# Attention and a mixture of experts on one core: the context products of a pair of heads sent as one block of 32 in place of two half blocks

## The chip, the cores and the metric

The kernel runs on one core of a Trainium2 chip. Its engines run their own lists of instructions in order and wait for one another through semaphores: TensorE multiplies (PE, its weight loads PEld), VectorE (DVE) and ScalarE (ACT) work on whole rows, GpSimd (POOL) here dispatches and gathers tokens, and SyncE (SP) issues transfers. The metric is the time of one execution in microseconds (us); the kernel before takes 1198.55 us, the median of 3 runs (1198.24 to 1198.72).

## The reference

The input is 8 batches of 512 tokens with 128 features. Everything is in float32.

```python
xn = layernorm(x)                                   # x: (8, 512, 128)
q, k, v = (xn @ W).reshape(8, 512, 16, 64)          # 16 heads of 64 features, for Wq, Wk, Wv
scores = einsum('bqhd,bkhd->bhqk', q, k) / 8 + position_bias      # 512 x 512 for each head
probs  = softmax(scores)
ctx    = einsum('bhqk,bkhd->bqhd', probs, v)        # the context products
attn   = ctx.reshape(8, 512, 1024) @ Wo
shared = gelu(xn @ ws1 + bs1) @ ws2 + bs2
gates  = the three largest of softmax(xn @ Wr + br), over 31 experts
routed = sum over experts of gate * (gelu(xn @ We1 + Be1) @ We2 + Be2)
out    = x + attn + shared + routed + xn
```

## The kernel before, in words

**Stages.** A prologue (to about 110 us) normalises the tokens, computes the shared part and the routing. Then comes attention for the first two batches (the early stage), while GpSimd sends tokens to their experts; then the experts (about 350 to 430 us); then attention for the other six batches, while GpSimd collects the experts' results. In the early stage the code of the two batches stands one after the other; of the six late batches the middle four share the code of a loop.

**A pair of heads.** Attention takes the 16 heads of a batch in 8 pairs (`hp`, called pair 0 to 7 here), and each pair in 8 steps (`k` = 0 to 7). A step is one head's scores for 128 queries against all 512 keys. The order of the work around it is written out by hand: each engine has a function `attend` with the same loop over steps, and in it conditions on `k` that say what else is issued there.

**TensorE's list in a step.** First the score product, in two passes (lines 1033 and 1034). At `k` 1 and 5 the context products of the pair before, half of them each time (`attend_half`, line 997). Then four transpositions of the probabilities of three steps earlier (`turn_probs`, line 977; `TURN_LAG` is 3): the last probabilities of a pair are so transposed in steps 0 to 2 of the next. Then, by step: at 0 the product with Wo of the pair two before (`mix`, lines 1006 and 1007), at 2 four transpositions of the sums' reciprocals (`turn_shares`, line 984), at 3 the projection of the next pair's keys, at 4 or 7 in some pairs that of values, at 6 the queries of the pair after next (three passes each, lines 941 to 943). The transposition of the next batch's tokens is in step 4 of pair 6, and the output's transposition of the batch before in step 3 of pair 1.

**VectorE's list in a step.** Line 560 adds the bias to the scores and takes the row's minimum of the negated scores (the shift; line 559 clears its cell). Then, by step: at 0 the reciprocal of the sums of the pair before (line 507) and its spreading (512), at 1 two low parts of the queries (490), at 2 and 3 two casts of queries each (497, 498), at 5 the copy of projected values where there is one (540), and two low parts of the keys (502), at 7 the scaling of the context of the pair before (518).

**ScalarE's list in a step.** Line 793 takes the exponential and the row's sum, in which the sum is read out by an instruction of its own. Line 769 then copies the transposed probabilities of three steps earlier out of their bank (the gather). By step: at 2 a copy of the spread shares (775), at 3 and 4 a copy of the keys each (762), at 6 a scaled copy of the queries (757).

**What waits for what.** Scores have two banks: score `m` waits for the shift of `m` - 2. Probabilities lie in a ring of 4: the shift of `m` waits for the transposition of `m` - 4. Transposed probabilities have two banks: the transposition of `m` waits for the exponential of `m` and the gather of `m` - 2. The gathers fill two halves of `pT`; a half block waits for the four gathers of its half, its first half also for the values and for the earlier context to be scaled. The next pair's first gather into a half waits for the half block that read it. The reciprocal waits for the last exponential of its pair, the scaling for both half blocks, `mix` for the scaling. The semaphore `attended` counts half blocks.

**Ends of a stage.** The first pair of a stage has no pair before it, and so no context products within its steps. `close_phase` sends the last three transpositions, then `mix`, then both half blocks of the last pair one behind the other.

Of the kernel before, what the change touches and what calls it, by code (L numbers as in the profile page):

```python
# [18 lines left out]
B, S, D = 8, 512, 128  # L19
H, DH = 16, 64  # L20
HP = H // 2
QT = S // P
# [21 lines left out]
EARLY = 2  # L44
FREE = 8
PAIR = 2 * QT
HALF = PAIR // 2
RING = 4
TURN_LAG = 3


def attention_moe(nc, x, Wq, Wk, Wv, Wo, table, ws1, bs1, ws2, bs2, expert_rows, Be2, Wr, br, onehot, out):
    ctx = ExitStack()
    with ctx:
# [166 lines left out]
        def cnt(n):  # L221

            return n + FREE
# [13 lines left out]

        TOKENS_AT = 6 * PAIR + 4

        def half_of(a):  # L240

            return slice(a * DH, (a + 1) * DH)
# [108 lines left out]
        def _(pool):  # L351
# [62 lines left out]
            pool.wait_ge(experts_loaded, 32)  # L414
            pool.wait_ge(attended, cnt(2 * EARLY * HP))
            pool.wait_ge(map_ready, 1)
# [54 lines left out]
        def _(dve):  # L471
# [42 lines left out]
            def context(p, parity):  # L514
                dve.wait_ge(attended, cnt(2 * (p + 1)))
                dve.wait_ge(mixed, cnt(p - 1))
                dve.wait_ge(shares_ready, cnt(p + 1))
                w.tensor_tensor(ctxT[:, parity, :], ctx_bank[:, :], shares[:, :], ALU.mult).then_inc(ctx_ready, 1)  # L518
# [17 lines left out]
            def copy_values(i, j):  # L536
                _, bank_no, t, half = V_PLAN[j]
                dve.wait_ge(v_projected, cnt(V_COUNT * i + j + 1))
                dve.wait_ge(attended, cnt(2 * HP * i - (0 if half else HP)))
                w.tensor_copy(v[half][:, t, :], proj_bank[bank_no][:, :]).then_inc(v_ready, 1)  # L540
# [205 lines left out]
        def _(act):  # L746
# [17 lines left out]
            def gather_turned(i, m):  # L764
                half, n, (a, qt) = m // HALF, SCORES * i + m, where(m)
                act.wait_ge(turned, cnt(n + 1))
                if m % HALF == 0:
                    act.wait_ge(attended, cnt(2 * HP * i + half - 1))
                a_.copy(pT[:, half % 2, a, :, m % 2 * P:(m % 2 + 1) * P],  # L769
                        turn_bank[m % 2][:, :].rearrange("p (k q) -> p k q", k=QT)).then_inc(pT_ready, 1)  # L770
# [39 lines left out]
            def close_phase(i, early=False):  # L810
                if early:
                    act.wait_ge(attended, cnt(2 * HP * (EARLY - 1) + HP))
                    act.dma_start(experts[:, LATE_EXPERTS:, :], expert_rows[:, LATE_EXPERTS:, :]).then_inc(experts_loaded, 16)
# [78 lines left out]
        def _(pe):  # L892
# [93 lines left out]

            def attend_half(i, hp, part):
                p = HP * i + hp
                pe.wait_ge(pT_ready, cnt(PAIR * p + HALF * (part + 1)))
                if part == 0:  # L990
                    pe.wait_ge(ctx_ready, cnt(p))
                    pe.wait_ge(v_ready, cnt(V_COUNT * i + (4 if hp < HP // 2 else V_COUNT)))
                rows = slice(part * S // 2, (part + 1) * S // 2)
                for kt in range(QT):
                    for a in range(2):
                        h = 2 * hp + a
                        last = T.matmul(ctx_bank[half_of(a), rows], v[h * 2 // H][:, kt, h % (H // 2) * DH:(h % (H // 2) + 1) * DH], pT[:, part, a, kt, :],  # L997
                                        start=kt == 0, stop=kt == QT - 1)
                last.then_inc(attended, 1)
# [21 lines left out]
            def attend(i, first, last, early=False):  # L1021
                next_values = not last and not (early and not first)
                for m in range(SCORES):
# [11 lines left out]

                    if k in (1, 5) and follows:
                        attend_half(i if hp > 0 else i - 1, (hp - 1) % HP, k // 4)
                    if m >= TURN_LAG:
# [27 lines left out]
            def close_phase(i, last):  # L1066
# [3 lines left out]
                mix(i, HP - 2)  # L1070
                for part in range(2):
                    attend_half(i, HP - 1, part)
                mix(i, HP - 1)
# [104 lines left out]
```

## Time and profile before

| What | Value |
|---|---|
| Median of 3 runs | 1198.55 us |
| The profiled execution | 1199.29 us, its span 1197.8 us |
| PE busy in the span | 1104.5 us (92%), 6969 instructions |
| DVE, ACT busy | 892.2 us (74%), 866.6 us (72%) |
| POOL busy | 316.9 us (26%) |
| Mean granted clock of TensorE | 0.974 of full |
| Context products (line 997) | 2048, 251.7 us busy in all, 389 ns of one |
| Chain that ended last | PE 77%, DVE 9%, issue 5%, ACT 3% |

The busy times are unions: products of TensorE overlap one another, so the 389 ns of one product are not its price in a row of products. The share of an engine is an average over prologue, attention and experts; in the stretches with attention all three of PE, DVE and ACT are busier than it says. The chain that ended last is followed back from the last instruction, so the engine with the largest share of it is the one that sets the end.

### The profile page before, as it was taken

The page shows a single profiled execution, that of the slowest core. Times are in us where ns is not written, and L with a number is a line of the kernel's source. Part 1 is how long each engine was busy: PE and PEld are TensorE (multiplying, and loading weights), DVE is VectorE, ACT ScalarE, POOL GpSimd, SP SyncE. Part 2 cuts the span into 40 slices and gives each one's busy share as a digit, 9 for nine tenths or more (in the row PEclk, how much of TensorE's full clock was granted, in tenths as well). Part 3 has the DMA queues.
Part 4 walks back from the last instruction along what each step waited for, and adds up shares of the span by engine and source line. Part 5 has one row for each costly group of instructions (what it writes and reads, how often), then busy time and mean ns, then how long its engine had stood idle before and what let it go on. Part 6 is the DMA issues. An engine that isn't in the chain of part 4 may idle for free.

```text
span 1197.8 us, 24243 instructions
## 1 busy us (share of the span) xinstructions
PE 1104.5 (92%) x6969; PEld 788.5 (66%) x6969; DVE 892.2 (74%) x2751; ACT 866.6 (72%) x2003; POOL 316.9 (26%) x356
## 2 busy tenths in 40 slices
PE   4728999999979989999999999999999999999997
PEld 2415676767658975666776666766676667767764
DVE  7897777877755558887877777777777787777773
ACT  2525788778856657777878767886788778887885
POOL 1330654654001137772240006000600051002000
PEclk9868999999999989999999999999999999999999
DMA  5937111112047741110010002000200020000000
GB/s 163 323 120 269 50 49 45 62 57 63 1 177 210 212 126 49 48 49 19 21 53 2 2 22 54 2 1 3 67 8 1 4 58 17 2 1 21 2 1 10
DMA packets 68100, 73.15 MB, mean 61 GB/s; under 512 B 6465, under 2 KB 55904, under 8 KB 67712
## 3 DMA queue, kind: packets, MB, share of 16 engines
q1 hardware_dynamic: 39392, 38.10, 10.0%
q0 software_dynamic: 8224, 19.41, 5.6%
q10 hardware_dynamic: 20352, 14.04, 3.6%
q8 instruction: 63, 1.03, 0.4%
q14 instruction: 69, 0.57, 0.2%
HBM read 41.60 MB, written 29.93 MB: 60 GB/s over the span
## 4 chain that ended last, share of the span: by engine, by line
PE 77%; DVE 9%; issue 5%; ACT 3%; DVEq 3%; DMA 2%; SPq 1%; ACTq 0%
PE bank L997 20%; PE bank L977 18%; PE bank L1033 9%; PE bank L1034 9%; PE bank L1007 5%; PE bank L941 4%; PE bank L943 3%; PE bank L942 3%; PE bank L984 2%; DVEq L723 2%; DVE ctxT L518 2%; DVE arena L731 1%; DVE q_high L498 1%; ACT arena L793 1%; ACT arena L769 1%
## 5 line engine op out<-in xcount | busy, mean ns | idle before, releaser
L793 ACT ACTIVATE arena<-arena,zmin 128x512 f32<-128x512 f32 x512 | 371.4, 725 | 154.6 <-DVE zmin L560 150.6
L560 DVE CUSTOM_DVE_ANT_0 arena<-bank,strip 128x512 f32<-128x512 f32 x512 | 350.5, 688 | 110.8 <-issue 101.0
L769 ACT COPY arena<-bank 128x512 f32<-128x512 f32 x512 | 294.5, 576 | 62.5 <-PE bank L977 59.3
L977 PE MATMUL bank<-mirror,arena 128*128 128x128 f32 x2048 | 314.9, 277 | 10.9 <-ACT arena L769 10.9
L977 PEld LDWEIGHTS bank<-mirror,arena 128*128 128x128 f32 x2048 | 240.8, 141 | 120.3 <-ACT arena L793 39.8
L1033 PE MATMUL bank<-keys,q_high 128*128 128x512 f32 x512 | 251.1, 490 | 12.8 <-DVE zmin L560 6.6
L997 PE MATMUL bank<-arena 128*64 128x256 f32 x2048 | 251.7, 389 | 0.2 <-DVE arena L540 0.2
L997 PEld LDWEIGHTS bank<-arena 128*64 128x64 f32 x2048 | 137.3, 138 | 104.3 <-issue 40.7
L1034 PE MATMUL bank<-keys,q_low 128*128 128x512 f32 x512 | 204.5, 399 | 0.0
L446 POOL TENSOR_TENSOR rest<-xr,xin 128x512 f32<-128x512 f32 x8 | 10.2, 1277 | 436.6 <-DVE o L534 436.5
L1033 PEld LDWEIGHTS bank<-keys,q_high 128*128 128x128 f32 x512 | 98.1, 192 | 40.9 <-issue 25.1
L1034 PEld LDWEIGHTS bank<-keys,q_low 128*128 128x128 f32 x512 | 98.8, 193 | 23.1 <-issue 14.9
L409 POOL DMA_INDIRECT expert_slots<-xr,slot_b x96 | 94.1, 980 | 54.5 <-issue 32.1
L442 POOL DMA_INDIRECT picked<-expert_outputs,slot_b x96 | 93.2, 971 | 33.5 <-issue 26.8
L793 ACT ACTIVATION_READ_ACCUMULATOR arena<-arena,zmin 128x1 f32 x512 | 97.9, 191 | 0.0
L502 DVE TENSOR_TENSOR keys<-bank,keys 64x512 fp32r<-64x512 f32 x128 | 88.1, 688 | 10.9 <-ACT keys L762 7.2
L490 DVE SCALAR_TENSOR_TENSOR q_low<-bank,q_own 64x512 fp32r<-64x512 f32 x128 | 87.8, 686 | 2.8 <-ACT q_own L757 1.9
L559 DVE MEMSET zmin<- 128x1 f32 x512 | 30.2, 59 | 77.2 <-PE bank L1034 73.5
L762 ACT CAST keys<-bank 64x512 fp32r<-64x512 f32 x128 | 74.5, 582 | 2.2 <-PE bank L943 0.7
L1007 PE MATMUL bank<-ctxT,wo 128*128 128x512 f32 x128 | 70.7, 634 | 3.2 <-DVE ctxT L518 1.6
L498 DVE CAST q_high<-q_own 64x512 fp32r<-64x512 f32 x128 | 62.3, 487 | 1.7
L497 DVE CAST q_high<-q_own 64x512 fp32r<-64x512 f32 x128 | 59.4, 464 | 2.1
(179 smaller groups left out, 1308.6 us busy)
## 6 DMA issues: line engine op xcount, KB each, us to landing
expert_slots<-picked SPq DMA_DIRECT2D x16, 512.0 KB, 5.1
picked<-expert_slots SPq DMA_DIRECT2D x32, 256.0 KB, 3.0
expert_outputs<-arena ACTq DMA_DIRECT2D x32, 256.0 KB, 3.2
strip<-bias_by_position SPq DMA_DIRECT2D x16, 448.0 KB, 5.9
xr<-normalised POOLq DMA_DIRECT2D x16, 256.0 KB, 3.3
arena<-in_expert_rows_dram ACTq DMA_DIRECT2D x1, 2698.5 KB, 8.7
arena<-_attn_hidden_states_dram SPq DMA_DIRECT2D x8, 256.0 KB, 4.5
normalised<-arena SPq DMA_DIRECT2D x2, 1024.0 KB, 5.8
```

What stands on the lines that cost most here:

```text
L409: g.indirect_dma_start(out=slots_dram[:, :], out_offset=bass.IndirectOffsetOnAxis(ap=slot_b[:, t, k:k + 1], axis=0), in_=xr[:, t, :], in_o ...
L442: g.indirect_dma_start(out=picked[:, t, k, :], out_offset=None, in_=expert_dram[:, :], in_offset=bass.IndirectOffsetOnAxis(ap=slot_b[:, t, ...
L490: last = w.scalar_tensor_tensor(reversed_rows(q_low[own, parity, a, :]), tiles(proj_bank[0][own, :]), -SCALE, reversed_rows(q_own[own, :]. ...
L502: w.tensor_tensor(keys[half_of(1 - a), parity, a, :], proj_bank[1][half_of(a), :], keys[half_of(a), parity, a, :].bitcast(F32), ALU.subtra ...
L560: w.tensor_tensor_reduce(out=probs[:, m % RING, :], in0=score_bank[m % 2][:, :], in1=strip[:, u, (QT - 1 - qt) * P:(QT - 1 - qt) * P + S], ...
L769: a_.copy(pT[:, half % 2, a, :, m % 2 * P:(m % 2 + 1) * P], turn_bank[m % 2][:, :].rearrange("p (k q) -> p k q", k=QT)).then_inc(pT_ready, 1)
L793: a_.activation(tile, tile, ACT.Exp, bias=zmin[:, k:k + 1], scale=-1.0, accum_out=psums[:, parity, qt, a:a + 1]).then_inc(exped, 1)
L977: last = T.transpose(turn_bank[m % 2][:, kt * P:(kt + 1) * P], probs[:, m % RING, kt * P:(kt + 1) * P], mirror[:, :])
L997: last = T.matmul(ctx_bank[half_of(a), rows], v[h * 2 // H][:, kt, h % (H // 2) * DH:(h % (H // 2) + 1) * DH], pT[:, part, a, kt, :], star ...
L1007: T.matmul(att_bank[:, :], wo[:, hp, :], ctxT[:, hp % 2, :], start=False, stop=hp == HP - 1).then_inc(mixed, 1)
L1033: T.matmul(score_bank[m % 2][:, :], q_high[:, parity, a, rows], keys[:, parity, a, :], start=True, stop=False)
L1034: T.matmul(score_bank[m % 2][:, :], q_low[:, parity, a, rows], keys[:, parity, a, :], start=False, stop=True).then_inc(scored, 1)
```

## The change

The context products of a pair now stand in one block of 32 at step 3 of the next pair, behind its fourth score product (`BURST = TURN_LAG`), where 16 stood at step 1 and 16 at step 5. `attend_pair` takes the place of `attend_half`: it waits once, for all eight gathers of the pair, for the context before to be scaled and for the values, sends the products of both halves, and adds one to `attended` where each half added one. All waits on `attended` count pairs instead of halves: GpSimd's before the experts, VectorE's for the scaling and for the values' buffers, ScalarE's before the closing transfer. ScalarE's gather waits for it at the first step of a pair only, in place of the first step of each half. In `close_phase` one call stands where two stood. Products, operands and their number are the same.

```diff
--- before.py
+++ after.py
@@ -236,6 +236,7 @@
             return V_BEFORE + sum(V_PLAN[j][0] <= (hp, k) for j in range(0 if next_values else V_BEFORE, V_COUNT))
 
         TOKENS_AT = 6 * PAIR + 4
+        BURST = TURN_LAG
 
         def half_of(a):
 
@@ -412,7 +413,7 @@
                 cleared()
 
             pool.wait_ge(experts_loaded, 32)
-            pool.wait_ge(attended, cnt(2 * EARLY * HP))
+            pool.wait_ge(attended, cnt(EARLY * HP))
             pool.wait_ge(map_ready, 1)
 
             def step(g, s, k):
@@ -512,7 +513,7 @@
                 w.tensor_copy(spread, rsum[:, parity, :, :].unsqueeze(3).broadcast_to([P, QT, 2, DH])).then_inc(spread_ready, 1)
 
             def context(p, parity):
-                dve.wait_ge(attended, cnt(2 * (p + 1)))
+                dve.wait_ge(attended, cnt(p + 1))
                 dve.wait_ge(mixed, cnt(p - 1))
                 dve.wait_ge(shares_ready, cnt(p + 1))
                 w.tensor_tensor(ctxT[:, parity, :], ctx_bank[:, :], shares[:, :], ALU.mult).then_inc(ctx_ready, 1)
@@ -536,7 +537,7 @@
             def copy_values(i, j):
                 _, bank_no, t, half = V_PLAN[j]
                 dve.wait_ge(v_projected, cnt(V_COUNT * i + j + 1))
-                dve.wait_ge(attended, cnt(2 * HP * i - (0 if half else HP)))
+                dve.wait_ge(attended, cnt(HP * i - (0 if half else HP // 2)))
                 w.tensor_copy(v[half][:, t, :], proj_bank[bank_no][:, :]).then_inc(v_ready, 1)
 
             def first_queries(p):
@@ -764,8 +765,8 @@
             def gather_turned(i, m):
                 half, n, (a, qt) = m // HALF, SCORES * i + m, where(m)
                 act.wait_ge(turned, cnt(n + 1))
-                if m % HALF == 0:
-                    act.wait_ge(attended, cnt(2 * HP * i + half - 1))
+                if m % PAIR == 0:
+                    act.wait_ge(attended, cnt(HP * i + m // PAIR))
                 a_.copy(pT[:, half % 2, a, :, m % 2 * P:(m % 2 + 1) * P],
                         turn_bank[m % 2][:, :].rearrange("p (k q) -> p k q", k=QT)).then_inc(pT_ready, 1)
 
@@ -809,7 +810,7 @@
 
             def close_phase(i, early=False):
                 if early:
-                    act.wait_ge(attended, cnt(2 * HP * (EARLY - 1) + HP))
+                    act.wait_ge(attended, cnt(HP * (EARLY - 1) + HP // 2))
                     act.dma_start(experts[:, LATE_EXPERTS:, :], expert_rows[:, LATE_EXPERTS:, :]).then_inc(experts_loaded, 16)
                 for m in range(SCORES - TURN_LAG, SCORES):
                     gather_turned(i, m)
@@ -984,18 +985,18 @@
                     last = T.transpose(proj_bank[0][:, t * P:(t + 1) * P], spread[:, t, :, :].rearrange("p a d -> p (a d)"), mirror[:, :])
                 last.then_inc(shares_turned, 1)
 
-            def attend_half(i, hp, part):
+            def attend_pair(i, hp):
                 p = HP * i + hp
-                pe.wait_ge(pT_ready, cnt(PAIR * p + HALF * (part + 1)))
-                if part == 0:
-                    pe.wait_ge(ctx_ready, cnt(p))
-                    pe.wait_ge(v_ready, cnt(V_COUNT * i + (4 if hp < HP // 2 else V_COUNT)))
-                rows = slice(part * S // 2, (part + 1) * S // 2)
-                for kt in range(QT):
-                    for a in range(2):
-                        h = 2 * hp + a
-                        last = T.matmul(ctx_bank[half_of(a), rows], v[h * 2 // H][:, kt, h % (H // 2) * DH:(h % (H // 2) + 1) * DH], pT[:, part, a, kt, :],
-                                        start=kt == 0, stop=kt == QT - 1)
+                pe.wait_ge(pT_ready, cnt(PAIR * (p + 1)))
+                pe.wait_ge(ctx_ready, cnt(p))
+                pe.wait_ge(v_ready, cnt(V_COUNT * i + (4 if hp < HP // 2 else V_COUNT)))
+                for part in range(2):
+                    rows = slice(part * S // 2, (part + 1) * S // 2)
+                    for kt in range(QT):
+                        for a in range(2):
+                            h = 2 * hp + a
+                            last = T.matmul(ctx_bank[half_of(a), rows], v[h * 2 // H][:, kt, h % (H // 2) * DH:(h % (H // 2) + 1) * DH], pT[:, part, a, kt, :],
+                                            start=kt == 0, stop=kt == QT - 1)
                 last.then_inc(attended, 1)
 
             def mix(i, hp):
@@ -1033,8 +1034,8 @@
                     T.matmul(score_bank[m % 2][:, :], q_high[:, parity, a, rows], keys[:, parity, a, :], start=True, stop=False)
                     T.matmul(score_bank[m % 2][:, :], q_low[:, parity, a, rows], keys[:, parity, a, :], start=False, stop=True).then_inc(scored, 1)
 
-                    if k in (1, 5) and follows:
-                        attend_half(i if hp > 0 else i - 1, (hp - 1) % HP, k // 4)
+                    if k == BURST and follows:
+                        attend_pair(i if hp > 0 else i - 1, (hp - 1) % HP)
                     if m >= TURN_LAG:
                         turn_probs(i, m - TURN_LAG)
                     elif not first:
@@ -1068,8 +1069,7 @@
                     turn_probs(i, m)
                 turn_shares(HP * (i + 1) - 1, HP * (i + 1) + (0 if last else 2))
                 mix(i, HP - 2)
-                for part in range(2):
-                    attend_half(i, HP - 1, part)
+                attend_pair(i, HP - 1)
                 mix(i, HP - 1)
                 turn_output(i)
```

## Rows read from the trace of the kernel before

**Rows 1.** Busy time by stretch: start:end, us, then engines, PEclk, DMA share, GB/s.

```profile
1140.00:1170.00 30.00, 29.87 (x194) 20.86 (x192) 23.32 (x76) 25.16 (x59) 0.00 (x0) 1.00 0.00 1
```

**Rows 2.** Chain of waits, 755 to 840: start, length, what.

```profile
756.32 1.88 PE bank L997 x16
...
771.29 1.88 PE bank L997 x16
...
785.59 1.88 PE bank L997 x16
...
801.54 1.88 PE bank L997 x16
...
819.82 2.68 PE bank L997 x16
...
835.96 1.88 PE bank L997 x16
```

**Rows 3.** Timeline of TensorE about 1148 to 1161: start, length, engine, line, instruction.

```profile
1148.14 0.40 PE L1034 MATMUL bank<-keys,q_low 128*128 128x512 f32 x1
1148.38 0.60 PE L977 MATMUL bank<-mirror,arena 128*128 128x128 f32 x4
1148.73 0.47 PE L941 MATMUL bank<-xnT,wk 128*128 128x512 f32 x1
...
1149.50 0.40 PE L1033 MATMUL bank<-keys,q_high 128*128 128x512 f32 x1
...
1156.97 1.13 PE L1007 MATMUL bank<-ctxT,wo 128*128 128x512 f32 x2
...
1158.17 0.40 PE L1034 MATMUL bank<-keys,q_low 128*128 128x512 f32 x1
1158.50 1.95 PE L997 MATMUL bank<-arena 128*64 128x256 f32 x16
1160.38 0.66 PE L977 MATMUL bank<-mirror,arena 128*128 128x128 f32 x4
1160.79 0.47 PE L1033 MATMUL bank<-keys,q_high 128*128 128x512 f32 x1
```

**Rows 4.** The same view of the closing phase.

```profile
1187.41 3.67 PE L997 MATMUL bank<-arena 128*64 128x256 f32 x32
```

**Rows 5.** Timeline of ScalarE in the same pair as rows 3.

```profile
1148.07 0.72 ACT L793 ACTIVATE arena<-arena,zmin 128x512 f32<-128x512 f32 x1 [0.72 <-DVE zmin L560]
...
1148.79 0.56 ACT L769 COPY arena<-bank 128x512 f32<-128x512 f32 x1
1149.26 0.58 ACT L775 COPY shares<-bank 128x512 f32<-128x512 f32 x1
...
1156.52 0.72 ACT L793 ACTIVATE arena<-arena,zmin 128x512 f32<-128x512 f32 x1
1157.13 0.20 ACT L793 ACTIVATION_READ_ACCUMULATOR arena<-arena,zmin 128x1 f32 x1
```

**Rows 6.** Timeline of VectorE in the same pair.

```profile
1147.34 0.69 DVE L560 CUSTOM_DVE_ANT_0 arena<-bank,strip 128x512 f32<-128x512 f32 x1
...
1156.85 0.69 DVE L560 CUSTOM_DVE_ANT_0 arena<-bank,strip 128x512 f32<-128x512 f32 x1
...
1157.46 0.20 DVE L507 RECIPROCAL rsum<-psums 128x8 f32<-128x8 f32 x1
1157.69 0.43 DVE L512 COPY arena<-rsum 128x512 f32<-128x512 f32 x1
...
1159.22 1.39 DVE L490 SCALAR_TENSOR_TENSOR q_low<-bank,q_own 64x512 fp32r<-64x512 f32 x2
```

**Rows 7.** Busy time by stretch, behind the seam of two batches.

```profile
819.00:822.00 3.00, 3.00 (x16) 1.49 (x17) 2.42 (x6) 1.28 (x3) 0.00 (x0) 0.60 0.00 0
```

**Rows 8.** Groups of instructions in 440 to 560, then in 1030 to 1150.

```profile
L498 DVE CAST q_high<-q_own 64x512 fp32r<-64x512 f32 x14 | 13.6, 968 | 0.2
...
L498 DVE CAST q_high<-q_own 64x512 fp32r<-64x512 f32 x15 | 6.3, 423 | 0.2
```

## The prediction

> **What bounds the kernel now.** I read the busy time by stretch first, then the chain of waits, then the instructions of one pair of heads on each engine. In a late stretch TensorE is busy 29.87 of 30 us at the full clock of 2.4 GHz (PEclk 1.00), ScalarE 25.16 and VectorE 23.32 [rows 1]. The chain of waits agrees: its pieces are nearly all TensorE's, and the first half block of each pair stands in it at regular distances [rows 2]. So TensorE sets the pace, but ScalarE has only 16% to spare and VectorE 22%. What the reader should ask is whether these two can live with a longer stretch in which TensorE sends them nothing.
>
> From the starts of the first half blocks, one pair takes 14.97 us with a value projection in it (756.32 to 771.29), 14.30 without (771.29 to 785.59), 15.95 with the next tokens (785.59 to 801.54), 18.28 across the seam of two batches of the loop and 16.14 after it [rows 2].
>
> **What the change saves on TensorE.** A half block of 16 takes 1.88 us until the next transposition starts (1158.50 to 1160.38). It begins 0.33 us after the start of the score's second pass (1158.17), where a transposition follows 0.24 after it (1148.14 to 1148.38), and the transposition behind it takes 0.41 to what follows (1160.38 to 1160.79) against 0.35 (1148.38 to 1148.73) [rows 3]. Where 32 products already stand together, in the closing phase, they show 3.67 us busy against 1.95 for 16 [rows 3, 4], so the second 16 cost 1.72. A block of 32 then costs 1.88 + 1.72 = 3.60, and the saving is 1.88 - 1.72 = 0.16 and one entry and exit, 0.09 + 0.06: 0.31 us for a pair.
>
> The Trainium skill (TensorEngine Tiling (Array Packing), Tiling Modes, Key Properties) says that a change of the array's tiling drains TensorE, and the products with 64 columns stand between ones with 128; by it the 0.31 us is two drains fewer. That would be the whole effect if TensorE went on setting the pace, and it is my first rival; the rows above give its size without the page.
>
> **What the change adds: a wait, and a drought.** Call the eight score products of a pair 0 to 7, the next pair's 0' to 7'. The last gather of a pair (ScalarE's copy of transposed probabilities) is issued behind exponential 2' of the next pair. The first half block, at score 1', needed only four gathers, long done; the second, at score 5', stood far behind the last. The new block at score 3' needs all eight. In the trace the last gather runs from 1148.79 to 1149.35 [rows 5], while TensorE has put out score 3' by 1148.38 [rows 3]: 0.97 us late already. And the half block that stood at score 1' no longer gives the others time to get there.
>
> While the block runs, ScalarE has only a share copy and exponential 3' to do, VectorE only shift 3' and four casts; gather 0' and shift 4' wait for TensorE's work behind the block. Both are done well before it ends, so every pair starts from the same point, and the period is a closed loop that can be added up. All waits are those in the code; times count from the start of the block.
>
> TensorE: transposition 0 starts at 3.60, the key product at 4.01 and score 4 at 4.78, since transposition to product is 0.35 (0.41 here) and a product of three passes 0.77 (1148.73 to 1149.50) [rows 3]. Score 4's second pass follows 0.23 later and ends 0.40 after that: 5.41. With 0.1 for the signal VectorE's shift 4 starts at 5.5.
>
> ScalarE: a shift is complete 0.69 after its start, the exponential follows 0.04 later (1147.34 to 1148.07), a gather 0.72 after the exponential starts, the next instruction 0.47 after the gather (1148.79 to 1149.26) [rows 5, 6], and I take the same behind its other copies. So exponential 4 starts at 6.23, gather 1 at 6.95, the second key copy at 7.42, done at 8.00; exponential 5 at 7.89, gather 2 at 8.61.
>
> VectorE: shift 5 at 6.36 (score 5 comes 0.9 after score 4); the first low key after it, the second only when the second key copy is there, 8.03 to 8.72; shift 6 at 8.82. ScalarE: exponential 6 at 9.55, gather 3 at 10.27, query copy at 10.73, exponential 7 at 11.20, its sum out at 12.01 (1156.52 to 1157.13, and 0.20) [rows 5]. VectorE has by then done shift 7, the context scaling and shift 0' and waits for that sum. The reciprocal starts at 12.05 and the spreading is over 0.66 later (1157.46 to 1158.12) [rows 6], at 12.7.
>
> TensorE meanwhile: transposition 5 needs gather 3 (10.9), the output product follows at 11.36, and score 1''s second pass 1.20 later (1156.97 to 1158.17) [rows 3], over at 12.96. So shift 1' starts at 13.0, the two low queries at 13.6 (shift to follower 0.61, the pair of them 1.39) [rows 6], shift 2' at 15.1, exponential 2' at 15.83, the last gather from 16.55 to 17.11. The next block starts at 17.15: **17.15 us against 14.30, 2.85 more**, for a pair without a value projection. TensorE's own work in it is 14.30 - 0.31 = 14.0.
>
> With a value projection at score 4, score 5 comes 0.77 later and VectorE copies the values (0.7, as its other instructions of this size) ahead of the low keys; the wait for the key copy vanishes, shift 6 starts at 9.9, and all behind it is 1.05 later: 18.2 against 14.97, 3.25 more. The pair with the next tokens has a copy on ScalarE and a subtraction on VectorE (0.7) there, and the queries wait for both: shift 6 at about 10.75, 19.1 against 15.95, 3.15 more. In the pair behind the first of a batch, output work adds on both sides; I take 3.25. The two pairs about the seam: a stop of some 2 us at the loop's end is in the 18.28; I put 19.7 and 18.9 (0.7 for the output's sum on VectorE) against 18.28 and 16.14, together 4.2 more. The early stage is unrolled and has no such stop; there I take 3.25 for each of the two, 6.5.
>
> **The sum.** There are 62 blocks inside the pairs, with 60 periods between them. Pairs 1 to 7 of a batch: 3.25 x 4 + 2.85 + 3.15 = 19.0; eight batches: 152. Seams: five late ones at 4.2, one early at 6.5: 27.5. The ends of the two stages: a first block that starts late and a closing that follows later, each between -0.31 and 3.25 as for a pair; I take the middle, 3 in all. A credit: in 440 to 560 one cast of the queries takes 0.97 us on average where a quiet stretch shows 0.42 [rows 8], 14 x 0.55 = 8 us; it now lies beside the block, and I credit 7. Sum: 152 + 27.5 + 3 - 7 = 176. The profiled execution took 1199.29 with a span of 1197.8, 0.74 over the median of 1198.55. So 1199.3 + 176 = 1375, by the median a little under. The two closing blocks were unbroken before too.
>
> Bounds of the unknown. The new wait's price is bounded below by minus 0.31 a pair (never reached) and above by 3.25, the loop. The nearest row, the 0.97 us lateness, is a wait in a pair whose half blocks are still where they were, so I take the loop.
>
> **The rivals.**
> *TensorE keeps the pace.* If the last gather arrives in time because the others run ahead, 62 x 0.31 = 19 us go: 1180. It decides from the point where the last gather ends before score 3' does. For it: 29.87 of 30 us [rows 1]. Against it: 1149.35 against 1148.38. 5%; and 3% that it and a small wait cancel: 1199.
> *Only the wait.* VectorE and ScalarE catch up and each block waits 0.97: 62 x (0.97 - 0.31) = 41: 1240. Against it: during the block VectorE has some 2.4 us of work, so it loses over 4 us. 8%.
> *A shorter loop.* If the links through the key copy and through exponential 7 don't bind, VectorE alone remains: shift 5 at 6.36, low keys to 7.0 + 1.4, five shifts, scaling, 0.66 and low queries to shift 2' at 13.8, block at 15.9: 1.6 more a pair, 60 x 1.6 - 7 = 89: 1288. 17%.
> *The clock falls too.* After the stop at a seam the granted clock is 0.60 in the stretch 819 to 822, between its two levels of 1.2 and 2.4 GHz [rows 7], and the half block takes 2.68 there [rows 2]. If the gaps of the new loop, together near 3 us a pair but none over 1.2, brought this into one pair in four, 15 x 2 us more: 1405. Against it: no gap as long as the seam's. 9%.
> The skill (TensorE: Matmul & The Clock Gate, HAM oscillation) warns that idle gaps between bursts of matmuls bring the lower clock back, again and again; by it this rival would be the rule. The trace agrees for the seam alone [rows 7].
> *The loop as added up*: 58%, its own range 1340 to 1400.
>
> **How the numbers follow.** The forecast is 1375. The range takes in the shorter loop and the lower clock and leaves out most of the first two rivals: 1265 to 1415. No change is within 0.2%, about what a measurement here can tell: 3%; faster 5%; slower 92%.
>
> **What would show it.** In the changed profile: 32 products in one piece of some 3.7 us; ahead of each, TensorE idle for near 1 us, put down to the gather (L769); behind it VectorE's shift waiting some 4 us for a score; the reciprocal waiting for exponential 7; block to block 17.2, 18.2 and 19; TensorE busy near 24 to 25 of 30 us, clock 1.00. If blocks follow each other every 14.0 us, or if the gather is no longer named ahead of them, the prediction is wrong.

## The result and the profile after

The changed kernel takes 1403.66 us (median of 4 runs, 1400.35 to 1405.84) against 1198.39 (1197.97 to 1198.72) for the kernel before: the ratio is 1.1711 [1.1687, 1.1734], 205 us more. The forecast was 1375 us. The profiled execution took 1400.35 us, with a span of 1398.9 at a mean granted clock of 0.971; the span has grown by 201.1 us. Lines 239 to 1070 of the kernel before stand one further down in the changed one.

In the chain that ended last TensorE's share falls from 77% to 48%, and those of VectorE, ScalarE and "issue" (time in which an engine waited for nothing that the profile shows) grow:

```profile
PE 48%; issue 20%; DVE 18%; ACT 9%; DVEq 3%; SPq 1%; DMA 1%; ACTq 0%
```

The view of busy time by stretch, late in the attention (start:end, us, then PE, PEld, DVE, ACT, POOL, PEclk, DMA share, GB/s), answers to [rows 1]: TensorE is busy for 25.84 of 30 us in place of 29.87, and VectorE and ScalarE are less busy too. When all three engines have spare time, look for a circle of waits.

```profile
1150.00:1180.00 30.00, 25.84 (x164) 17.32 (x163) 17.86 (x55) 19.54 (x45) 1.33 (x2) 1.00 0.02 6
```

The circle stands in the timelines of one pair, here one without a value projection, from one block to the next (start, length, engine, line, instruction; in brackets the idle time before it and who ended it). TensorE, to be laid beside [rows 3]:

```profile
1341.96 3.67 PE L998 MATMUL bank<-arena 128*64 128x256 f32 x32 [0.98 <-ACT arena L770]
1345.57 0.66 PE L978 MATMUL bank<-mirror,arena 128*128 128x128 f32 x4
...
1346.98 0.40 PE L1035 MATMUL bank<-keys,q_low 128*128 128x512 f32 x1
...
1349.68 0.63 PE L978 MATMUL bank<-mirror,arena 128*128 128x128 f32 x4 [0.50 <-ACT arena L770]
...
1351.74 0.63 PE L978 MATMUL bank<-mirror,arena 128*128 128x128 f32 x4 [0.27 <-ACT arena L770]
...
1353.07 0.63 PE L978 MATMUL bank<-mirror,arena 128*128 128x128 f32 x4 [0.24 <-ACT arena L770]
...
1354.63 0.40 PE L1035 MATMUL bank<-keys,q_low 128*128 128x512 f32 x1
...
1357.22 0.63 PE L985 MATMUL bank<-mirror,arena 128*128 128x128 f32 x4 [0.66 <-DVE q_low L491]
...
1359.28 3.67 PE L998 MATMUL bank<-arena 128*64 128x256 f32 x32 [0.97 <-ACT arena L770]
```

ScalarE in the same pair:

```profile
1346.26 0.58 ACT L770 COPY arena<-bank 128x512 f32<-128x512 f32 x1 [3.15 <-PE bank L978]
...
1348.25 0.72 ACT L794 ACTIVATE arena<-arena,zmin 128x512 f32<-128x512 f32 x1 [0.73 <-DVE zmin L561]
...
1349.56 0.58 ACT L763 CAST keys<-bank 64x512 fp32r<-64x512 f32 x1
...
1353.32 0.72 ACT L794 ACTIVATE arena<-arena,zmin 128x512 f32<-128x512 f32 x1
...
1357.94 0.72 ACT L794 ACTIVATE arena<-arena,zmin 128x512 f32<-128x512 f32 x1 [0.85 <-DVE zmin L561]
...
1358.66 0.56 ACT L770 COPY arena<-bank 128x512 f32<-128x512 f32 x1
```

And VectorE:

```profile
1347.45 0.06 DVE L560 MEMSET zmin<- 128x1 f32 x1 [4.47 <-PE bank L1035]
1347.52 0.69 DVE L561 CUSTOM_DVE_ANT_0 arena<-bank,strip 128x512 f32<-128x512 f32 x1
...
1350.18 0.69 DVE L503 TENSOR_TENSOR keys<-bank,keys 64x512 fp32r<-64x512 f32 x1 [0.44 <-ACT keys L763]
...
1350.91 0.69 DVE L561 CUSTOM_DVE_ANT_0 arena<-bank,strip 128x512 f32<-128x512 f32 x1
...
1354.16 0.20 DVE L508 RECIPROCAL rsum<-psums 128x8 f32<-128x8 f32 x1 [0.58 <-ACT arena L794]
1354.39 0.43 DVE L513 COPY arena<-rsum 128x512 f32<-128x512 f32 x1
1355.07 0.69 DVE L561 CUSTOM_DVE_ANT_0 arena<-bank,strip 128x512 f32<-128x512 f32 x1 [0.25 <-issue]
...
1355.68 1.39 DVE L491 SCALAR_TENSOR_TENSOR q_low<-bank,q_own 64x512 fp32r<-64x512 f32 x2
...
1357.21 0.69 DVE L561 CUSTOM_DVE_ANT_0 arena<-bank,strip 128x512 f32<-128x512 f32 x1
```

Read it as a ring. During the 32 products and the work that follows them up to score 4, VectorE stands still for 4.47 us; ScalarE stands still for 3.15, up to the transposition behind the block. VectorE starts the shift of score 4 at 1347.52, and from there on every engine waits in turn for another (the brackets of 0.24 to 0.85), until the last gather, at 1358.66, lets the next block go at 1359.28. One turn takes 17.32 us, against 14.31 in the kernel before for the same kind of pair (14.30 by [rows 2]).

A wait costs TensorE more than its bracket says. Behind a score's second pass that lasts 0.40 us the next instruction starts after 0.23 if nothing holds it (1346.98 to 1347.21), and the bracket counts only from the end of the 0.40. So the five brackets, 2.64 us, are less than the 3.32 by which the turn is longer than the 14.0 us that the prediction put for TensorE's own work.

The totals of waits (waiting line, released by; us in total, times, longest) show the same over all 62 blocks. First TensorE's:

```profile
PE bank L998 <- ACT arena L770: 64.5, 62, 1.6
PE bank L978 <- ACT arena L770: 45.0, 86, 1.0
PE bank L985 <- DVE q_low L491: 40.5, 61, 1.0
```

Then those of the two engines that starve behind the block:

```profile
DVE zmin L560 <- PE bank L1035: 287.4, 69, 6.6
ACT arena L770 <- PE bank L978: 198.3, 64, 4.8
```

### The profile page after: what moved, and what is told of

Read it like the earlier page. It is cut to its first block, busy times and chain, and to the rows that moved or that the text cites. A ratio compares the mean times of both kernels' runs of the same rounds, so it can differ in the third digit from the quotient of the medians.

```text
span 1398.9 us, 24115 instructions
## 1 busy us (share of the span) xinstructions
PE 1152.1 (82%) x6969; PEld 793.3 (57%) x6969; DVE 887.5 (63%) x2751; ACT 876.2 (63%) x2003; POOL 315.8 (23%) x356
## 4 chain that ended last, share of the span: by engine, by line
PE 48%; issue 20%; DVE 18%; ACT 9%; DVEq 3%; SPq 1%; DMA 1%; ACTq 0%
PE bank L998 17%; PE bank L978 11%; ACT arena L770 5%; DVE arena L561 4%; PE bank L1008 4%; DVE q_low L491 4%; PE bank L1034 3%; PE bank L1035 3%; ACT arena L794 3%; PE bank L942 2%; DVEq L724 2%; DVE keys L503 2%; PE bank L944 2%; PE bank L943 2%; DVE zmin L561 1%
## 5 line engine op out<-in xcount | busy, mean ns | idle before, releaser
L978 PE MATMUL bank<-mirror,arena 128*128 128x128 f32 x2048 | 318.1, 278 | 46.0 <-ACT arena L770 45.0
L978 PEld LDWEIGHTS bank<-mirror,arena 128*128 128x128 f32 x2048 | 234.1, 141 | 183.2 <-ACT arena L794 78.2
L998 PE MATMUL bank<-arena 128*64 128x256 f32 x2048 | 239.9, 388 | 64.5 <-ACT arena L770 64.5
L998 PEld LDWEIGHTS bank<-arena 128*64 128x64 f32 x2048 | 144.1, 139 | 160.1 <-ACT arena L770 77.8
L985 PE MATMUL bank<-mirror,arena 128*128 128x128 f32 x256 | 40.8, 282 | 40.7 <-DVE q_low L491 40.5
L498 DVE CAST q_high<-q_own 64x512 fp32r<-64x512 f32 x128 | 58.3, 455 | 2.1
```

The source lines that it names most:

```text
L978: last = T.transpose(turn_bank[m % 2][:, kt * P:(kt + 1) * P], probs[:, m % RING, kt * P:(kt + 1) * P], mirror[:, :])
```

## The experiments

**Where the block stands, and where the halves stand.** The theory under test: what TensorE, VectorE and ScalarE do in turn is a ring, and the block is a link of it. Its rivals: the new wait for the last gather is the price; a piece of 32 products starves the others wherever it stands.

Experiment block5: the block of 32 behind score 5', in the place of the former second half, with a third half of `pT` so that gathers needn't wait for it (the lines that use the new slot, and the waits that go with it, are left out here).

```diff
-        BURST = TURN_LAG
+        BURST = 5
...
-        pT = part_of_arena(16, 2 * QT).rearrange("p (g a t q) -> p g a t q", g=2, a=2, t=QT)
+        pT = part_of_arena(12, 3 * QT).rearrange("p (g a t q) -> p g a t q", g=3, a=2, t=QT)
...
+        def slot_of_half(hp, part):
+            return 1 if part else hp % 2 * 2
...
```

> The block of 32 stays whole but stands at step 5 instead of step 3, with a third half buffer for the transposed probabilities, so that the next pair's gathers don't wait for it; all products as in the change. At step 5 the last gather is long done. Theory (closed loop: what decides is which of VectorE's and ScalarE's work still lies beside TensorE's block and which lies in line with it): low keys and value copies now lie beside the block, the two low queries at step 1 have no cover any more, and TensorE waits for them ahead of the shares' transposition by about 0.95 us a pair; less the 0.31 saved, 0.65 more than before a pair: about 1240 us. Rival 'only the wait for the gather': with the wait gone TensorE sets the pace and saves 0.31 a pair: 1180. Rival 'a block of 32 starves the others wherever it stands': about 1400.

Measured: 1231.04 us, 1.0277 [1.0253, 1.0301]. A pair takes 15.02 us without values and 15.72 with them, against 14.31 and 14.97 before. No wait stands ahead of the block; what is left is one at the transposition of the shares (TensorE's timeline, these two rows of one pair):

```profile
1163.71 3.67 PE L1002 MATMUL bank<-arena 128*64 128x256 f32 x32
...
1175.21 0.63 PE L989 MATMUL bank<-mirror,arena 128*128 128x128 f32 x4 [0.84 <-DVE q_low L495]
```

So 32 products in one piece are not the harm by themselves: two steps later, with no gather waiting for them, the change costs 33 us in place of 205.

Experiment half35: the kernel before, its first half moved from step 1 to step 3, the second still at 5.

```diff
-                    if k in (1, 5) and follows:
+                    if k in (3, 5) and follows:
```

> The kernel before with its two half blocks at steps 3 and 5 in place of 1 and 5. The one at step 3 needs the first four gathers only, so no new wait for a gather arises and no block is longer; what is gone is the half block at step 1, beside which VectorE makes the two low queries. Theory: TensorE reaches the shares' transposition at step 2 early and waits about 1 us there for the low queries: 1 us more a pair, about 1258 us. Rivals 'only the wait for the last gather' and 'the length of 32': 1198, as before.

Measured: 1254.76 us, 1.0469 [1.0441, 1.0496]; 15.32 and 16.02 us a pair. There is neither a long block nor a late gather here, and still 1.01 to 1.05 us a pair are lost, at the same wait as in block5:

```profile
1199.90 0.63 PE L984 MATMUL bank<-mirror,arena 128*128 128x128 f32 x4 [0.85 <-DVE q_low L490]
```

The half block at score 1' had been the work that TensorE did while VectorE made the two low queries. Against half35, block5 is 0.30 us a pair shorter in both kinds of pair, with the same wait (0.84 and 0.85) in each, so the 0.30 lies in TensorE's own work. The prediction put the gain of merging the halves at 0.31, and this agrees. It is no pure test of it: the first half has moved too, `pT` has a third half, and over the whole run the two differ by 24 us, 0.38 for each of the 62 blocks.

Experiment half13: the kernel before, its second half moved from step 5 to step 3, the first still at 1.

```diff
-                    if k in (1, 5) and follows:
-                        attend_half(i if hp > 0 else i - 1, (hp - 1) % HP, k // 4)
+                    if k in (1, 3) and follows:
+                        attend_half(i if hp > 0 else i - 1, (hp - 1) % HP, k // 2)
```

> The kernel before with its two half blocks at steps 1 and 3 in place of 1 and 5; the second half block so has the same wait for the last gather at the same place as the change, but the block there is half as long. Theory (closed loop): the chain from the half block at step 3 over score 4, VectorE, ScalarE and the last gather is shorter by 1.72 us, but the half block at step 1 stands in TensorE's part of it again; adding up gives 16.4 us a pair without values and about 17.4 with: 2.1 to 2.5 more than before, about 1335 us. Rival 'only the wait': 62 x 0.97 = 60 more than before, 1258. Rival 'the length of 32 is the cause': as before, 1198.

Measured: 1336.68 us, 1.1157 [1.1133, 1.1182]; 16.49 and 17.37 us a pair. The gather is late here too, ahead of a half block:

```profile
1281.07 1.95 PE L997 MATMUL bank<-arena 128*64 128x256 f32 x16 [0.89 <-ACT arena L769]
```

Moving this half alone costs 2.18 us in a pair without values, of the 3.01 that the change costs there. Its wait is 0.89 of it, so the wait can't be the whole price.

Experiment lag2: the changed kernel with transpositions and gathers one step earlier, the block still at 3.

```diff
-TURN_LAG = 3
+TURN_LAG = 2
...
-        BURST = TURN_LAG
+        BURST = 3
```

> The change (block of 32 at step 3) with probabilities transposed two steps after their scores in place of three, so that the last gather is issued at step 1 and the block no longer waits for it. Theory (closed loop): without that wait the block follows score 3 at once, but score 3 follows the shares' transposition, which waits for the low queries, which wait for the shift at step 1 as before: 16.1 to 16.2 us a pair without values in place of 17.31; about 1330 us. Rival 'only the wait': back to TensorE's pace, 1180 to 1200.

Measured: 1330.06 us, 1.1095 [1.107, 1.112]; 16.39 and 17.16 us a pair. The wait ahead of the block is gone, and 0.93 us of the 3.01 that the change costs a pair without values; the other 2.08 stay:

```profile
1275.25 3.67 PE L998 MATMUL bank<-arena 128*64 128x256 f32 x32
...
1290.62 0.63 PE L985 MATMUL bank<-mirror,arena 128*128 128x128 f32 x4 [0.66 <-DVE q_low L491]
```

The ring now closes at the shares' transposition, 0.9 us sooner. A wait that is seen shows where a ring closes, and not how much longer than the work the ring is. What the shorter lag costs by itself, in the kernel before, was not run.

**What is in the ring.** If the ring sets the pace, work on it costs its length, and work off it next to nothing. A reduction of 0.69 us on VectorE, whose result nothing uses, was put at two places of the changed kernel, and at one of them in the kernel before.

Experiment after_extra1: behind the low queries, in step 1, where VectorE is a link of the ring.

```diff
                         low_queries(p + 1, 1 - parity)
+                        w.tensor_reduce(small["var"][:, 0:1], strip[:, 0, 0:S], AX, ALU.add)
```

> The change with one more VectorE instruction in each pair at step 1, behind the two low queries: a sum over a row of 512 into a cell that nobody reads, some 0.6 us (the trace will tell its length x). Theory (closed loop): between the low queries and shift 2' the instruction stands in the chain from block to block, so its whole length is added once a pair: 62 x 0.6 = 37 us. Rival 'VectorE, at 63% of the span, has room': nothing, 1404.

Measured: 1478.92 us (1474.95 to 1490.49), 1.2387 [1.2313, 1.2462]: 75 us more than the changed kernel, twice what was expected. Undisturbed pairs take 17.91 and 18.81 us, 0.60 more, most of the operation's 0.69; over 60 periods that is 36. The other half is the clock. Its profiled span is 1473.9 us, at a mean clock of 0.948, and 26 of its 62 blocks take 5.1 to 6.6 us, mostly 5.3, in place of 3.67, where the changed kernel has 3 such blocks. VectorE's row of the added operation:

```profile
1371.08 0.69 DVE L578 TENSOR_REDUCE var<-strip 128x1 f32<-128x512 f32 x1
```

And busy time by stretch, before and in one of those blocks:

```profile
1412.00:1415.00 3.00, 1.32 (x8) 0.93 (x10) 2.90 (x10) 1.58 (x4) 0.00 (x0) 0.96 0.00 0
1415.00:1418.00 3.00, 3.00 (x16) 1.65 (x16) 0.77 (x2) 0.90 (x3) 0.00 (x0) 0.50 0.00 0
```

TensorE had been busy for 1.32 of 3 us with the wait for the gather at its end, 1.58 us there, and the block behind it runs at a granted clock of 0.50, the lower level of 1.2 GHz. The 23 such blocks more than in the changed kernel, at 1.65 us each, are 38 us; with the 36 that comes to 74 for the 75.

Experiment after_extra6: the same reduction in step 6, behind the shift, where VectorE later waits for the sum of exponential 7 anyway.

```diff
+                    if k == 6 and follows:
+                        w.tensor_reduce(small["var"][:, 0:1], strip[:, 0, 0:S], AX, ALU.add)
                     if k == 7 and follows:
```

> The change with the same VectorE instruction at step 6, behind the shift, in place of step 1. Theory (closed loop): the reciprocal behind it waits 0.58 us for exponential 7, so the instruction goes into a gap and little or nothing is added: 0 to 6 us, 1404 to 1410. Rival 'VectorE's work as a whole sets the pace': 37 us more, as at step 1.

Measured: 1403.89 us, 1.1734 [1.1689, 1.1779], against 1403.66 without it; 17.37 and 18.25 us a pair, 0.06 and 0.04 more. The same 0.68 us of work is nearly free here:

```profile
1354.40 0.68 DVE L584 TENSOR_REDUCE var<-strip 128x1 f32<-128x512 f32 x1
```

Experiment before_extra1: the edit of after_extra1 in the kernel before.

> The kernel before with the same VectorE instruction at step 1, behind the two low queries. Theory: VectorE waits 0.96 us there for score 2, which stands behind the half block; the instruction goes into that gap: 0 to 5 us, 1198 to 1203. Rival 'VectorE is as near to the limit before as after': 37 us more.

Measured: 1199.83 us, 1.0015 [0.9992, 1.0037]: no difference that can be measured. There it comes out of VectorE's idle time ahead of shift 2', of which 0.24 us is left:

```profile
1128.82 0.69 DVE L577 TENSOR_REDUCE var<-strip 128x1 f32<-128x512 f32 x1
1129.75 0.06 DVE L559 MEMSET zmin<- 128x1 f32 x1 [0.24 <-PE bank L1035]
```

The three runs together show that the spare time which VectorE had at this place before has gone.

Experiment half_products: the changed kernel with 16 products in the block, of the same shape; half of the context's sum over keys is left out.

```diff
-                    for kt in range(QT):
+                    for kt in range(QT // 2):
...
-                                            start=kt == 0, stop=kt == QT - 1)
+                                            start=kt == 0, stop=kt == QT // 2 - 1)
```

> The change with half of the context products left out: each block sums over 256 of the 512 keys, 16 products in place of 32, at the same place. Theory (closed loop): the block lies in line with everything, so all 1.72 us go from each pair: 60 x 1.72 = 103 and the ends, about 1298 us. Rival 'VectorE and ScalarE set the pace by their own work, the block lies beside it': little changes, 1380 to 1404.

Measured: 1284.93 us, 1.0734 [1.0687, 1.0781]; 15.59 and 16.48 us a pair, 1.72 to 1.73 less. That is the whole length of 16 products (1.72 by [rows 3, 4]), although TensorE had 2.6 us of idle time a pair (the five brackets of its timeline above). So TensorE's block is itself a link of the ring, and not work beside it. It came out 13 us below what was expected. The three seams inside the loop are a part of that: they take 17.69 to 17.74 us each in place of 23.03, 22.58 and 23.54, together 16 us less where three times 1.72 would be 5.

**The seams.** A seam is the passage from one batch to the next. The middle four of the late batches share the code of a loop, and at the end of a turn TensorE stops. The first instruction behind one such seam, in the kernel before and in the changed one:

```profile
816.53 0.49 PE L1033 MATMUL bank<-keys,q_high 128*128 128x512 f32 x1 [1.87 <-issue]
```

```profile
935.28 0.79 PE L1034 MATMUL bank<-keys,q_high 128*128 128x512 f32 x1 [2.99 <-issue]
```

The stop took 2.27, 1.87 and 1.86 us before and takes 2.81, 2.99 and 3.33 after. Both kernels were run with the loop written out on TensorE, VectorE and ScalarE; TensorE's part of the edit:

```diff
-            with pe.Fori(EARLY + 1, B - 1) as i:
+            for i in range(EARLY + 1, B - 1):
                 attend(i, False, False)
```

> The kernel before with the loop over the four middle late batches written out, on TensorE, VectorE and ScalarE; nothing else is changed. Theory: the three seams inside the loop lose their stop, 18.83, 18.28 and 17.46 us between first half blocks becoming 15.34 as at the seams outside it, and the slow clock behind them goes (15.99 and 16.14 becoming 15.34): about 10 us less, 1188. Rival 'the longer program stops elsewhere': 1198 or more.

> The change with the same loop written out. Theory: the three seams inside the loop take 23.03, 22.58 and 23.54 us between blocks, the two outside it 18.38 and 18.21; written out all take about 18.3: 14 us less, about 1389. Then the part of the miss that belongs to the loop's ends is 14 of the 28 us. Rival: the seams cost the same written out, 1404.

Measured: before_straight 1190.9 us, 0.9951 [0.9935, 0.9967], 0.5% faster than the kernel before and the only version here that beats both kernels; after_straight 1388.83, 1.1608 [1.1585, 1.1631]. The seams fall to 15.34 us in the first, like the seams outside the loop, and to 18.2 in the second, like its pairs with values. The profiled spans shrink by 8.5 us (1197.8 to 1189.3) and by 12.8 (1398.9 to 1386.1), so by these spans the loop's end accounts for 4 of the 201 us. By the ratios, 0.5% and 1.0% of the kernel before, it is some 6.

**A shorter ring around the late block.** Experiment block5_shares3: block5 with the shares' transposition, where it waited, one step later.

```diff
-                    if k == 2 and follows:
+                    if k == 3 and follows:
                         turn_shares(p - 1, p + (2 if pair_after else 1))
```

> The kernel with the block of 32 at step 5 and a third half buffer, with the shares' transposition moved from step 2 to step 3, behind the transposition of the probabilities there. Theory: TensorE's wait of 0.84 us for the low queries then lies behind score 3 and another transposition; what is late next is the gather of step 1 and, where values are projected, the copy of the shares: pairs without values 0.4 less, with values 0.15 less: about 1220 us. Rival 'that wait is not what block and step 5 cost': 1231 as without.

Measured: 1219.75 us, 1.0201 [1.0182, 1.0219]; 14.68 and 15.48 us a pair, 0.34 and 0.24 less than block5. The wait moves to the transposition ahead of it, for a gather:

```profile
1178.78 0.63 PE L982 MATMUL bank<-mirror,arena 128*128 128x128 f32 x4 [0.41 <-ACT arena L774]
```

With this arrangement the block of 32 stays behind the two halves by 2%.

## Why the prediction was right, and where it missed

**The ring, link by link.** The prediction added up the pair without values from the start of its block. The rows of the pair that starts at 1341.96 give, beside it:

| Link | Predicted | Measured |
|---|---|---|
| shift 4 starts | 5.5 | 5.56 |
| exponential 4 | 6.23 | 6.29 |
| second key copy | 7.42 | 7.60 |
| shift 6 | 8.82 | 8.95 |
| exponential 7 | 11.20 | 11.36 |
| reciprocal | 12.05 | 12.20 |
| shift 1' | 13.0 | 13.11 |
| shift 2' | 15.1 | 15.25 |
| exponential 2' | 15.83 | 15.98 |
| last gather | 16.55 | 16.70 |
| next block | 17.15 | 17.32 |

Each event came in the order named; the key copy came 0.18 late and the rest carried that on. One link on the list does not bind. The reciprocal waits for exponential 7, but its spreading is over at 1354.82, and shift 1' starts at 1355.07, behind score 1', whose second pass ends at 1355.03. So the ring runs over gather 3, the transposition that waits 0.24 us for it (1353.07) and the output product to score 1', and exponential 7 has some 0.2 us to spare. The prediction's own sums had the two in this order too, 12.7 against 12.96. The pairs with values take 18.21 us (+3.24, predicted +3.25), the others 17.31 (+3.00, predicted +2.85) and, with tokens, 19.37 (+3.42, predicted +3.15). The saving of 0.31 by merging fits the 0.30 between half35 and block5.

**The sum against the span.** Predicted were 175.5 us, and 201.1 came:

| Term | Predicted | Measured |
|---|---|---|
| pairs 1 to 7 of eight batches | 152 | 160.0 |
| seams | 27.5 | 42.5 |
| ends of the two stages | 3 | 8.1 |
| credit for slow casts in batch 2 | -7 | -9.5 |

*The seams* are the term that missed most. The step that failed is "five late ones at 4.2", taken from one seam of the loop: 19.7 us for the pair across the seam and 18.9 for the next one. The next one came out at 18.79. The first did not. Only three of the five seams lie inside the loop and have its stop, and there it took 22.6 to 23.5 us. Written out it takes 18.2, and the stop of 2.81 to 3.33 us comes on top of that (its growth against the kernel before is 0.5 to 1.5), and then products at a granted clock of 0.50 (782 to 788 behind the first of them). The prediction gave no working for the 19.7, which is 1.5 us over the 18.2, less than the stop alone. The two other late seams gained 6.49 and 6.24 us and behave like the early one, which gained 6.24 in all where 6.5 was predicted. So 4.2 was too small for any seam: the three inside the loop gained 7.0, 7.0 and 9.5, some 4.5 us more in all than the three outside it.

*The ends* were taken in the middle of a wide bound, and came near or over its upper end. In the early stage the first block starts 4.84 us later (111.42 to 116.26; a part of that is only its place two steps further on) and the closing adds 0.34: 5.2. In the late stage 5.07 less 2.11 make 3.0. The bound of 3.25 for a stage, one pair's loss, held in the second alone. The first blocks start about equally late; the difference is in the closing, and its cause is not shown.

*The pairs* gained 8 us over the forecast, of which the tokens and the pairs without values are some 3.4 (8 x 0.27 and 8 x 0.15) and three blocks at the lower clock some 5.

*The credit* was right in its reason. In the kernel before, the three pairs of batch 2 with long casts took some 9 us more than their like (1.4 of it a half block at a lower clock, 3.30 us at 527.43), and behind the casts TensorE waited 1.22, 1.02 and 1.92 us for a shift (L1033 at 459.90, 493.88 and 526.77). In the changed kernel the casts are still long in that batch, but they lie beside the block, and the same wait is 0.39 us at most. Line 498 of [rows 8] is line 499 here (440 to 680, which holds batch 2; line, operation, count, then busy us and mean ns):

```profile
L499 DVE CAST q_high<-q_own 64x512 fp32r<-64x512 f32 x20 | 11.6, 579 | 0.3
```

**The rivals.** *TensorE keeps the pace* fell: it has 2.6 us of idle time a pair, and blocks follow each other every 17.3 us and not every 14.0. *Only the wait* (1240) fell by lag2, which has no wait ahead of the block and takes 1330, and by half13, where the wait is 0.89 of 2.18 us. *A shorter loop* fell in the trace by one of its two conditions: the key copy does bind, as the row of line 503 shows by its bracket of 0.44. Exponential 7 does not, though line 508 waits 0.58 us for it; in its place gather 3 binds.

*The clock falls too* was put at one pair in four. It holds for three blocks of 62 in the profiled execution, all in the pair behind the first of a batch, where output work on VectorE makes the gather later. TensorE's timeline of one of them, and the stretches about it:

```profile
962.55 5.23 PE L998 MATMUL bank<-arena 128*64 128x256 f32 x32 [1.55 <-ACT arena L770]
```

```profile
960.00:963.00 3.00, 1.45 (x8) 0.86 (x10) 2.92 (x10) 1.86 (x5) 0.00 (x0) 0.89 0.25 90
963.00:966.00 3.00, 3.00 (x18) 1.80 (x16) 0.48 (x2) 0.62 (x2) 0.00 (x0) 0.54 0.34 105
```

The prediction said that no gap would be over 1.2 us; in this pair it is 1.47 to 1.56 in six of the eight batches, and the step failed there. In the other pairs it is mostly 0.98, and the blocks there take 3.67 us. The prediction also says that by the Trainium skill (TensorE: Matmul & The Clock Gate, HAM oscillation) this rival would be the rule. That goes too far: the section describes waits longer than the bursts between them, and here a wait of 0.97 to 1.56 us stands ahead of a block of 3.67.

**What stays open.** Why the stop at the loop's end is longer in the changed kernel; that it is the loop's is shown, what lengthens it is not. The length of the block is not the reason: the stop takes 2.83 to 3.42 us in half13, whose pieces are of 16, and 1.61 to 1.87 in block5, whose pieces are of 32. And what exactly makes the clock fall. The block of the batch before, at the same place, has the same gap ahead of it, in a stretch in which TensorE did less still, and it is not slow (TensorE's timeline, then its stretch):

```profile
809.97 3.67 PE L998 MATMUL bank<-arena 128*64 128x256 f32 x32 [1.55 <-ACT arena L770]
```

```profile
807.00:810.00 3.00, 1.12 (x8) 0.72 (x8) 2.92 (x10) 1.64 (x5) 0.00 (x0) 1.00 0.25 69
```

Nor does it take a gap of that length: in after_straight the block at 135.76 takes 5.36 us behind a wait of 0.97, at a granted clock of 0.50 (136 to 139).

## What to carry to other kernels

When engines hand work to each other in a circle, add the circle up link by link before moving a long piece on the bounding engine: the engine that is busy all the time hides how little the others have to spare, and a piece put between their inputs and their outputs is charged in full. A small piece of work in the middle of a step may be the cover for another engine's work, so ask what it covers before merging it away. Removing the wait that the profile names moves the place at which the circle closes (here it gave back 0.93 of 3.01 us a pair); an extra operation at two places shows which links are on it.

## What the runs showed of the hardware

The clock cost as much as the added work did. With an addition of 0.60 us a pair, which lengthened the gap ahead of the block from 0.98 to 1.58 us, the granted clock was low in 26 of 62 blocks, and the price doubled, from 36 to 75 us. The Trainium skill (TensorE: Matmul & The Clock Gate, HAM oscillation) describes such a falling back of the clock, again and again, in a matmul kernel with waits longer than the bursts between them; the run after_extra1 shows it in 26 blocks, and the changed kernel in 3, behind waits shorter than the bursts.

The loop on three engines cost the kernel before 8.5 us of its profiled span, 5.6 by the medians, with a stop of 1.86 to 2.27 us on TensorE at each of the three seams inside it. The Trainium skill (Runtime: NRT & Kernel Launch, Instruction fetch mechanics) says that a branch to code that isn't at hand makes the engine fetch it before it can go on, so that written-out code is preferred; before_straight agrees in the result, 0.9951 [0.9935, 0.9967], though no run here shows the fetch itself.
